# First sweep of a cross-attention kernel in 13 chunks per unit: twelve of 512 keys and one of the 65 keys left of all heads

**Trace summary.** How to read it: one execution, slowest core, us unless ns; L and a number is a source line. 1 busy time by engine, 2 the same in 40 slices (tenths; PEclk the granted TensorE clock), 3 DMA queues, 4 the chain that set the end, 5 groups by cost and what they waited for, 6 DMA issues and landing times.

```text
span 683.7 us, 16931 instructions
## 1 busy us (share of the span) xinstructions
PE 620.1 (91%) x6822; PEld 269.2 (39%) x6822; DVE 550.4 (80%) x664; ACT 548.0 (80%) x1092; POOL 258.4 (38%) x382
## 2 busy tenths in 40 slices
PE   2887885999999999999999999999999999998997
PEld 2564553233333333333333333333333333333486
DVE  4873654789999999999999999999999999994141
ACT  2763554789999999999999999999999999998542
POOL 8121064446426342734273437425542422241100
PEclk9998997899999999999999999999999999999999
DMA  8889485655253436343624262344324343100001
GB/s 283 255 260 326 148 279 173 190 159 131 50 137 84 99 66 170 61 107 59 170 51 98 50 170 67 82 112 108 98 49 123 60 109 64 16 3 3 1 24 40
DMA packets 47210, 77.52 MB, mean 113 GB/s; under 512 B 9855, under 2 KB 32423, under 8 KB 47130
## 3 DMA queue, kind: packets, MB, share of 16 engines
q1 hardware_dynamic: 44812, 76.28, 41.7%
q10 hardware_dynamic: 2318, 0.13, 0.2%
HBM read 49.54 MB, written 26.53 MB: 111 GB/s over the span
## 4 chain that ended last, share of the span: by engine, by line
PE 47%; DVE 29%; ACT 8%; issue 5%; DMA 5%; SPq 4%; ACTq 1%; POOL 1%; POOLq 0%; DVEq 0%
DVE mx_part L984 26%; PE ps L1305 17%; PE ps L1287 9%; PE ps L1239 8%; ACT pt L862 6%; PE ps L1162 2%; PE ps L1167 2%; PE ps L1345 2%; SPq L437 2%; PE ps L1358 2%; DMA work<-in_ctx 1%; PE ps L1153 1%; PE ps L1264 1%; DMA k_scr<-pt 1%; DMA k_scr<-k_pool 1%
## 5 line engine op out<-in xcount | busy, mean ns | idle before, releaser
L984 DVE TENSOR_REDUCE mx_part<-ps 128x2 f32<-128x800 f32 (+1 forms) x512 | 480.3, 987 | 62.6 <-PE ps L1239 55.1
L862 ACT ACTIVATE pt<-ps 128x512 f32<-128x512 f32 (+1 forms) x832 | 451.9, 596 | 58.8 <-PE ps L1287 38.5
L1305 PE MATMUL ps<-pt,v_op 128*32 128x256 f32 (+1 forms) x3328 | 267.2, 393 | 6.8 <-issue 5.9
L1287 PE MATMUL ps<-q_ops,k_op 54*128 54x256 bf16 (+1 forms) x1664 | 163.9, 276 | 13.4 <-ACT pt L862 6.7
L1239 PE MATMUL ps<-k_op,q_ops 54*128 54x400 bf16 (+1 forms) x1024 | 173.5, 339 | 1.0 <-DVE mx_part L984 0.8
L1305 PEld LDWEIGHTS ps<-pt,v_op 128*32 128x32 f32 (+1 forms) x3328 | 66.7, 108 | 98.8 <-ACT pt L862 50.5
L1287 PEld LDWEIGHTS ps<-q_ops,k_op 54*128 54x128 bf16 (+1 forms) x1664 | 57.3, 96 | 108.9 <-ACT pt L862 81.6
L1239 PEld LDWEIGHTS ps<-k_op,q_ops 54*128 54x128 bf16 x1024 | 48.8, 93 | 117.5 <-DVE mx_part L984 58.3
L638 POOL CAST mx_bf<-mx_t 8x128 bf16<-8x128 f32 x32 | 9.0, 280 | 166.3 <-ACT mx_t L826 166.3
L660 POOL TENSOR_TENSOR o_inv<-work,one_neg 128x8 f32<-128x8 f32 x32 | 52.7, 1648 | 19.0 <-ACT work L841 16.5
L607 POOL CAST k_pool<-k_pool 128x1601 bf16<-128x1601 f32 x7 | 10.7, 1522 | 95.1 <-DMA k_pool<-k_scr 59.4
(11 more groups left out here) (162 smaller groups left out, 433.9 us busy)
## 6 DMA issues: line engine op xcount, KB each, us to landing
k_scr<-k_pool SPq DMA_DIRECT2D x24, 400.2 KB, 5.2
k_op<-k_scr SPq DMA_DIRECT2D x64, 150.1 KB
k_op<-k_scr SPq DMA_DIRECT2D x64, 100.1 KB
work<-in_ctx SPq DMA_DIRECT2D x8, 768.0 KB
v_scr<-v_op SPq DMA_DIRECT2D x8, 768.0 KB
q_ops<-q_scr SPq DMA_DIRECT2D x128, 48.0 KB
v_in<-v_scr SPq DMA_DIRECT2D x8, 768.0 KB
k_pool<-k_scr SPq DMA_DIRECT2D x7, 800.5 KB, 7.7
```

The source lines that it names most:

```text
L862: act.activation(pt[0:r, slot, hb * BANK:(hb + 1) * BANK], bank(step_bank(g, t, hb))[0:r, :], ACT.Exp).then_inc(exp_done, 1)
L984: nc.vector.tensor_reduce(mx_part[:, g % 2, :, pr, qt, n], ps[:, 2 * (c % 2):2 * (c % 2) + 2, 0:hi - lo], AX.X, ALU.max).then_inc(s1_done, 1)
L1287: m = nc.tensor.matmul(outs[hb][:, pr, :], kv_k[half(hb, 0, KR), slot, pr, t * P:t * P + r], q2_op[half(hb, 0, KR), slot, pr, :], start=(a ...
L1305: m = nc.tensor.matmul(bank(PV_BANK)[32 * h:32 * h + 32, 0:S], v_op[0:r, g, t, h, :], pt[0:r, (KT * g + t) % 4, (h % 2) * BANK + (h // 2) ...
```

**Old kernel.**

- time, median of 3 runs: 685.52 us (682.37 to 686.67)
- profiled execution: 685.54 us, span 683.7 us
- PE (TensorE matmul) busy: 620.1 us, 91%
- DVE (VectorE) busy: 550.4 us, 80%
- ACT (ScalarE) busy: 548.0 us, 80%
- chain that ended last, by engine: PE 47%, DVE 29%, ACT 8%, issue 5%, DMA 5%
- DVE mx_part L984, 512 reduces: 480.3 us busy, 987 ns each
- PE ps L1239, 1,024 matmuls: 173.5 us busy, 339 ns each

**Computes.**

```python
# x (8, 256, 128), ctx_1024 (8, 1601, 128), mask (256, 1601), 16 heads of 8
q, k, v = split_heads(layernorm(x) @ Wq + bq), split_heads(ctx @ Wk + bk), split_heads(ctx @ Wv + bv)
scores = einsum('bhqd,bhkd->bhqk', q, k) / sqrt(8) + mask
attn = softmax(scores, axis=-1)
x = x + tanh(g_xattn) * (merge(einsum('bhqk,bhkd->bhqd', attn, v)) @ Wo + bo)
x = x + tanh(g_ffn) * ffn(layernorm(x))      # two linear layers, 128 -> 512 -> 128, weights fake-quantised, low-rank terms, gelu
```

**Modification.** A unit's first sweep is cut at the PSUM bank, 512 keys, instead of into four equal ranges. That gives three full ranges for each pair of heads and query tile, 12 chunks, and a thirteenth that holds the last 65 keys of both pairs and both query tiles, side by side: 4 x 65 = 260 columns in each of two banks, with eight matmuls and one reduce that writes eight maxima per partition. Since a unit has 13 steps, `chunks_ahead` now gives every step one chunk, in its second half, behind the products. The parity of the banks follows the running number of the chunk, as 13 is odd. The lead stays 11 steps: 11 chunks ahead of the unit in place of 13. The other arm (a general mask) adds its mask in the same chunks.

```diff
@@ -33,13 +33,14 @@
     G = NH // HG
     QT = S // P
     KT = -(-KEYS // P)
+    BANK = 512
     TAIL = KEYS - (KT - 1) * P
     FULL = KT - 1
     BODY = FULL * P
-    BANK = 512
     PR = HG // 2
     ROWS = 64
-    RANGES = 4
+    RANGES = -(-KEYS // BANK)
+    REST = KEYS - (RANGES - 1) * BANK
     PARTS = 3
     K_PART = [0, 1, 2, 0, 1, 0]
     Q_PART = [0, 0, 0, 1, 1, 2]
@@ -56,7 +57,7 @@
     EPS = 1e-5
     QMAX = 127.0
     MAGIC = 1.5 * 2.0 ** 23
-    CHUNKS = 2 * QT * HG
+    CHUNKS = PR * QT * (RANGES - 1) + 1
     QC = 4
     CT = B * QT // QC
     ARM = 3
@@ -80,8 +81,7 @@
 
     def span(n):
 
-        edges = [0] + [(KEYS * (k + 1) + RANGES - 1) // RANGES for k in range(RANGES)]
-        return edges[n], edges[n + 1]
+        return n * BANK, min((n + 1) * BANK, KEYS)
 
     def half(hb, lo, hi):
 
@@ -977,12 +977,17 @@
             center_x(1)
 
             def chunk(i, g, c):
-                pr, qt, n = c // (QT * RANGES), c // RANGES % QT, c % RANGES
-                lo, hi = span(n)
                 pos = CHUNKS * (G * i + g) + c
+                par = pos % 2
                 dve.wait_ge(s1_ready, pos + 1)
-                nc.vector.tensor_reduce(mx_part[:, g % 2, :, pr, qt, n], ps[:, 2 * (c % 2):2 * (c % 2) + 2, 0:hi - lo],
-                                        AX.X, ALU.max).then_inc(s1_done, 1)
+                if c < CHUNKS - 1:
+                    pr, qt, n = c // (RANGES - 1) // QT, c // (RANGES - 1) % QT, c % (RANGES - 1)
+                    nc.vector.tensor_reduce(mx_part[:, g % 2, :, pr, qt, n], ps[:, 2 * par:2 * par + 2, 0:BANK],
+                                            AX.X, ALU.max).then_inc(s1_done, 1)
+                else:
+                    nc.vector.tensor_reduce(mx_part[:, g % 2, :, :, :, RANGES - 1].rearrange("p b r t -> p b (r t)"),
+                                            ps[:, 2 * par:2 * par + 2, 0:PR * QT * REST].rearrange("p b (x k) -> p b x k", k=REST),
+                                            AX.X, ALU.max).then_inc(s1_done, 1)
                 if c == CHUNKS - 1:
                     u = G * i + g
                     if u > 1:
@@ -1223,21 +1228,31 @@
 
                 u = G * i + g
                 slot = g % G
-                pr, qt, n = c // (QT * RANGES), c // RANGES % QT, c % RANGES
-                lo, hi = span(n)
                 pos = CHUNKS * u + c
+                par = (CHUNKS * g + c) % 2
                 if c == 0:
                     pe.wait_ge(kq_loaded[slot], UNIT_LOADS * (i + g // G + 1))
                     pe.wait_ge(ext_out[slot], 32)
                 if not (isinstance(i, int) and pos < 2):
                     pe.wait_ge(s1_done, pos - 1)
-                outs = [ps[:, 2 * (c % 2) + hb, 0:hi - lo] for hb in range(2)]
+                if c < CHUNKS - 1:
+
+                    parts = [(c // (RANGES - 1) // QT, c // (RANGES - 1) % QT, c % (RANGES - 1), 0)]
+                else:
+
+                    parts = [(pr, qt, RANGES - 1, (pr * QT + qt) * REST) for pr in range(PR) for qt in range(QT)]
                 if arm == "general":
-                    for out in outs:
-                        nc.tensor.matmul(out, ident[:, :], mask_c[:, qt, lo:hi], start=True, stop=False)
-                for hb in range(2):
-                    m = nc.tensor.matmul(outs[hb], q1_op[half(hb, 0, KR), slot, pr, qt * P:(qt + 1) * P],
-                                         kv_k[half(hb, 0, KR), slot, pr, lo:hi], start=(arm != "general"), stop=True)
+                    for pr, qt, n, at in parts:
+                        lo, hi = span(n)
+                        for hb in range(2):
+                            nc.tensor.matmul(ps[:, 2 * par + hb, at:at + hi - lo], ident[:, :], mask_c[:, qt, lo:hi],
+                                             start=(at == 0), stop=False)
+                for pr, qt, n, at in parts:
+                    lo, hi = span(n)
+                    for hb in range(2):
+                        m = nc.tensor.matmul(ps[:, 2 * par + hb, at:at + hi - lo], q1_op[half(hb, 0, KR), slot, pr, qt * P:(qt + 1) * P],
+                                             kv_k[half(hb, 0, KR), slot, pr, lo:hi], start=(arm != "general" and at == 0),
+                                             stop=((pr, qt, n, at) == parts[-1]))
                 m.then_inc(s1_ready, 1)
 
             def ring_free(what, i):
```

**Effect.** The edit cost 2.2% of the run time.

The changed kernel takes 700.76 us (median of 4 runs, 699.36 to 702.79) against 685.13 us (4 runs, 682.37 to 686.67) for the kernel before: a ratio of 1.0218, 95% interval 1.0181 to 1.0256. The forecast was 677.5 us; the time went up by 15.6 us instead. The profiled execution's span grew from 683.7 to 697.6 us.

The account below looks back on a forecast made before the run. VectorE was taken as busy nearly throughout a 15.84 us unit, TensorE nearly as full, both allowing about 15.5 after; 28 units x 0.3 us saved 8.4 us, little elsewhere, giving 677.5 us, range 669 to 686.

Parts of the forecast that it names:

- little in the head and the tail, which keep their work: Outside the loop of 28 units: the change saves little there, because the work stays the same; no size given.
- VectorE's relief: Loop, VectorE's reduces: 12 x 1.18 + 0.66 = 14.8 us against 16 x 0.946 = 15.1, so 0.3 us less per unit.
- 28 x 0.3 = 8.4 us: Whole loop: 28 units, each 0.3 us shorter, save 8.4 us in all.
- TensorE's step: Loop, TensorE: each step has exactly one chunk and takes 1.13 us, so 13 steps take 14.7 us.
- The 0.06 us in it for 112 more columns: Loop, TensorE: a chunk grows by 112 columns, adding some 0.06 us.
- the row named for them: Profile of the chain of waits in a one-chunk step before: 0.28 + 0.22 + 0.57 = 1.07 us; its rate priced the added columns.
- turns and waits: Loop, TensorE: turns and the wait for the maximum bring the 13 steps from 14.7 to about 15.5 us per unit.
- The way to the other side: Loop: chunk behind products pays 0.28 us switch, holds back scores until VectorE frees a bank; 0.2 us more per unit, 691 us.

**Why the prediction was wrong.**

The forecast was 677.5 us, 8 us faster; the kernel became 15.6 us slower, 700.76 against 685.13 us. Of the 23.3 us between forecast and measurement, 14.7 are a delay in the head, the part before the even loop, and about 7.4 are the gain that the loop was to bring (8.4 forecast, 1.0 measured over 29 units of four heads each).

**The head does not keep its work in its place.** The prediction said "little in the head and the tail, which keep their work"; this step failed. The main cause of the slower time is that three pieces of work, the splits of the queries, are tied to fixed chunk numbers: with fewer chunks they came later, and the head ended 14.7 us later. The head projects keys, values and queries while VectorE already reduces the first chunks. VectorE's program places three splits of the queries into bf16 parts by chunk number, and the change left these numbers alone (cut from VectorE's program):

```python
for c in range(CHUNKS + FIRST):          # before 16 + 13 = 29, after 13 + 11 = 24
    if c in (8, 15, 22):
        split_q((c - 1) // 7)
    chunk(0, c // CHUNKS, c % CHUNKS)
```

TensorE spreads the same chunks over 17 steps of the head (15 to 31). With 29 chunks the splits follow the first chunk of steps 19, 23 and 27; with 24 chunks they follow the second chunk of steps 19, 24 and 29. The last two come one and two steps later. What makes that dear is a chain around the SP queue (the DMAs that SyncE issues one after another): the split releases the store of the queries, the next load of a batch item's context stands behind that store in the queue, and TensorE's next steps wait for the load. The middle split came 6.0 us later, the context load behind it 5.5 us later, the last split 14.75 us later, and the third unit's maximum 14.7 us later. With the splits alone put back to their old steps the changed kernel took 687.68 us, so their places cost 13.1 of the 15.6 us. With the splits alone put late in the kernel before, behind the first chunk of steps 24 and 29, it took 696.03 us, 10.4 more, with its loop unchanged at 15.84 us per unit. What is left with the splits put back, 2.1 us against the kernel before on the same chip, stays open: it may be the larger chunks, the shorter lead or spread.

The Trainium skill's page "PSUM — Partial Sum Buffer", section "Engine vs sequencer instructions", states that VectorE's queue is strict FIFO. The trace agrees: in the kernel before, the queries for the middle split had been written by 82.0 us, yet VectorE idled 3.42 us for TensorE's chunk, reduced it at 87.15 us and started the split only behind it, at 88.06 us.

**VectorE's relief came about and was worth nothing.** The estimate was 1,024 elements in 1.18 us apart and 520 in 0.66, 0.3 us less per unit. Measured were 1.22 us busy (two reduces back to back in 2.36 us, so 1.14 apart) and 0.69; the reduces are busy 6.8 us less in sum, 0.21 per unit. But "28 x 0.3 = 8.4 us" took VectorE's saving as the unit's. A unit took 15.87 us after and 15.84 before. With VectorE's reduces cut to half of their keys, the changed loop did not move (468.6 us for 29 units either way), and the old loop gained 0.06 us per unit. VectorE's 29% of the chain of waits was a tie with TensorE, not a price of its own.

**TensorE's step came out near, the rest of its unit was too short.** Forecast was 1.13 us per step, measured 1.11. The 0.06 us in it for 112 more columns do not follow from the row named for them (0.28 us for 400 columns gives 0.08); measured were 0.04, from 0.28 to 0.32 us. For turns and waits the prediction added 0.8 us to the 13 steps and came to 15.5; measured were 15.87 - 13 x 1.11 = 1.4 us. The prediction saw that TensorE was nearly as full as VectorE, but not that its order with ScalarE already filled 15.8 us. When, with the splits put back, the large chunks of the changed kernel were cut to half on TensorE as well as on VectorE, the unit fell by 0.29 us (2 runs), and there ScalarE, at 1.09 us per step, took over.

**The way to the other side was named, but it is not what made the kernel slower.** It said that a chunk behind the products costs more and holds back the next scores until VectorE has freed a bank, for 0.2 us more per unit and 691 us in all. The step's price is the same either way (1.11 behind, 1.12 ahead, as the scores get cheaper where the chunk gets dearer). Once per unit the place matters: the first products wait until ScalarE has emptied their bank, the chunk stands between these late products and the next scores, and ScalarE waits 0.34 us. VectorE has no part in this wait, as the loop did not move with its reduces halved. With the chunk moved ahead of the products, and the splits put back, the kernel took 679.99 us, 29 units in 463.5 us in place of 468.6. That is 0.18 us per unit of gain which the change gave up, and not a cause of the slower time, as the loop after was no slower than the loop before.

**What to carry to other kernels.**

When a count changes, look for everything placed by the old count, above all in other engines' programs and outside the loop that the change is about: three literal chunk numbers were worth 10 to 13 us here, while the loop it was tuned for stayed as it was. Where engines are nearly tied, as here, the share of the chain of waits that one of them holds (29% for VectorE) is not what its relief is worth; relief on VectorE alone was worth 0.06 us of 15.84. A piece of work that is free to move belongs where its engine waits anyway, not between a late result and what another engine waits for; here its place was worth 0.18 us per unit.

**What the runs showed of the hardware.**

What a piece of a TensorE step takes depends on what stands ahead of it: a 512-key chunk took 0.32 us on the chain of waits behind the products and 0.22 behind the scores, while the scores took 0.22 behind such a chunk and 0.33 behind the products. Eight matmuls of 65 columns for the last chunk took 0.30 us in the timeline, less than two of 512 (0.39).

TensorE's clock has two levels, 1.2 and 2.4 GHz, and the head shows both. In the changed kernel TensorE was busy for 0.38 of the 7 us from 98 to 105 us, and from 105 to 112 us its granted clock was 0.64 of full speed, a mean of the two levels. The stage from the arrival of a batch item's context to the last projection took 11.8 us there (105.70 to 117.53). With the splits put back and the chunk moved ahead of the products, the same stage with the same chunks went at the full clock and took 9.8 us (100.28 to 110.11). So an estimate from these two stages is that the slower clock made up 2.0 of the 14.7 us in the head; no run takes it alone. The first products of the second sweep ran near the lower level in both kernels, at 0.52 (118 to 126 us, before) and 0.51 (131.8 to 137.5 us, after), so they make no difference.
